# An expert layer's hidden activations produced transposed, with the first-layer weights as the stationary operand

### What does this kernel compute?

```python
def _L1_ffn_ref(x, router_w, w1, w2, w3):      # 8 experts, top 2, 128 channels, hidden width 341
    flat = x.reshape(-1, C)
    probs = jax.nn.softmax(flat @ router_w.T, axis=-1)
    topk_probs, topk_idx = jax.lax.top_k(probs, TOP_K)
    ...
    h1 = jnp.einsum('nc,ehc->neh', flat, w1)
    h3 = jnp.einsum('nc,ehc->neh', flat, w3)
    h = jax.nn.silu(h1) * h3
    y = jnp.einsum('neh,ech->nec', h, w2)
    out = jnp.einsum('ne,nec->nc', gates, y)
```

### Which lines change?

W1 and W3 of the slot's expert are copied one slot ahead into a double buffer `WS`, W1 by ScalarE and W3 by VectorE. The weights are now the stationary operand, in three chunks of the hidden width (128, 128 and 85 columns), and the transposed rows the moving one, so that the hidden activations come out of both products transposed. The three transposes and the copy after them go. SiLU and the product run over 384 columns in place of 341. ScalarE and VectorE each read the packed expert numbers at the start of a group, as TensorE did and still does. The second layer's product follows the first layer's in the loop as before.

```diff
-        SH = XT[:, 0:2 * HID].rearrange("p (a h) -> p a h", a=2)
-        HH = X[:].rearrange("p t c -> p (t c)")[:, 0:2 * HID].rearrange("p (a h) -> p a h", a=2)
+        HP3 = P * len(HC)
+        SH = XT[:, 0:2 * HP3].rearrange("p (a h) -> p a h", a=2)
+        WS = XBC[:].rearrange("p m t -> p (m t)")[:, 0:4 * HID].rearrange("p (a w h) -> p a w h", a=2, w=2)
...
+        def experts_of(eng, t):
+            packed = eng.value_load(TBI[0:1, 1, bass.ds(t, 1)], min_val=0, max_val=E ** DIGITS - 1)
+            return [packed // E ** j % E for j in range(DIGITS)]
...
-            def hidden(n, par, expert, between):
+            def hidden(n, par, between):
                 pe.wait_ge(s("gxt_ready"), n)
-                cols = bass.ds(expert * HID, HID)
-                mm(pX[:, 512 * par:512 * par + HID], GXT[:, par, :], W1[:, cols], start=True, stop=True).then_inc(s("h1_ps"), 1)
+                pe.wait_ge(s("w1_ready"), n)
+                for k, (h0, hn) in enumerate(HC):
+                    last = mm(pX[0:hn, 512 * par + P * k:512 * par + P * k + P], WS[:, par, 0, h0:h0 + hn], GXT[:, par, :], start=True, stop=True, skip_group_check=True)
+                last.then_inc(s("h1_ps"), 1)
                 between()
-                mm(pY[:, 512 * par:512 * par + HID], GXT[:, par, :], W3[:, cols], start=True, stop=True).then_inc(s("h3_ps"), 1)
-
-            def hidden_T(n, par):
+                pe.wait_ge(s("w3_ready"), n)
+                for k, (h0, hn) in enumerate(HC):
+                    last = mm(pY[0:hn, 512 * par + P * k:512 * par + P * k + P], WS[:, par, 1, h0:h0 + hn], GXT[:, par, :], start=True, stop=True, skip_group_check=True)
+                last.then_inc(s("h3_ps"), 1)
+
+            def result(n, par, expert):
                 pe.wait_ge(s("hh_ready"), n)
-                if not (isinstance(n, int) and n == 1):
-                    pe.wait_ge(s("hT_ready"), n - 1)
-                for k, (h0, hn) in enumerate(HC):
-                    last = nc.tensor.transpose(pc[0:hn, P * k:P * k + P], HH[:, par, h0:h0 + hn], ident[:])
-                last.then_inc(s("hT_ps"), 1)
...
+            def weights(par, expert):                                  # ScalarE
+                A(WS[:, par, 0, :], W1[:, bass.ds(expert * HID, HID)], ACT.Copy).then_inc(s("w1_ready"), 1)
...
             def group(t):                                              # ScalarE
+                experts = experts_of(act, t)
                 for j in range(GROUP):
                     if not (isinstance(t, int) and t + j == SLOTS - 1):
+                        weights((j + 1) % 2, experts[j + 2])
                         rows_T(t + j + 2, (j + 1) % 2)
                     silu(t + j + 1, j % 2)
...
-                tt(HH[:, par, :], SH[:, par, :], pY[:, 512 * par:512 * par + HID], ALU.mult).then_inc(s("hh_ready"), 1)
-
-            def turned(n, par):
-                dve.wait_ge(s("hT_ps"), n)
-                v.tensor_copy(HT[:, par].rearrange("p k t -> p (k t)"), pc[:, 0:P * len(HC)]).then_inc(s("hT_ready"), 1)
+                tt(HT[:, par].rearrange("p k t -> p (k t)"), SH[:, par, :], pY[:, 512 * par:512 * par + HP3], ALU.mult).then_inc(s("hh_ready"), 1)
+
+            def weights(par, expert):                                  # VectorE
+                v.tensor_copy(WS[:, par, 1, :], W3[:, bass.ds(expert * HID, HID)]).then_inc(s("w3_ready"), 1)
...
             def group(t):                                              # VectorE
+                experts = experts_of(dve, t)
                 for j in range(GROUP):
-                    if not (isinstance(t, int) and t + j == 0):
-                        turned(t + j, (j - 1) % 2)
+                    if not (isinstance(t, int) and t + j == SLOTS - 1):
+                        weights((j + 1) % 2, experts[j + 2])
                     gated(t + j + 1, j % 2)
                     take_gates(t, j)
```

More of the change, by code:

```diff
@@ L509, in x_T @@
                 nc.tensor.transpose(pa[:, 0:P], GX[:, j, 0:C], ident[:]).then_inc(s("gxt_ps"), 1)
-            def experts_of(t):
-                packed = pe.value_load(TBI[0:1, 1, bass.ds(t, 1)], min_val=0, max_val=E ** DIGITS - 1)
-                return [packed // E ** j % E for j in range(DIGITS)]
-            def hidden(n, par, expert, between):
+            def hidden(n, par, between):
                 pe.wait_ge(s("gxt_ready"), n)
-                cols = bass.ds(expert * HID, HID)
-                mm(pX[:, 512 * par:512 * par + HID], GXT[:, par, :], W1[:, cols], start=True, stop=True).then_inc(s("h1_ps"), 1)
+                pe.wait_ge(s("w1_ready"), n)
+                for k, (h0, hn) in enumerate(HC):
+                    last = mm(pX[0:hn, 512 * par + P * k:512 * par + P * k + P], WS[:, par, 0, h0:h0 + hn], GXT[:, par, :], start=True, stop=True, skip_group_check=True)
+                last.then_inc(s("h1_ps"), 1)
                 between()
-                mm(pY[:, 512 * par:512 * par + HID], GXT[:, par, :], W3[:, cols], start=True, stop=True).then_inc(s("h3_ps"), 1)
-            def hidden_T(n, par):
-                pe.wait_ge(s("hh_ready"), n)
-                if not (isinstance(n, int) and n == 1):
-                    pe.wait_ge(s("hT_ready"), n - 1)
-                for k, (h0, hn) in enumerate(HC):
-                    last = nc.tensor.transpose(pc[0:hn, P * k:P * k + P], HH[:, par, h0:h0 + hn], ident[:])
-                last.then_inc(s("hT_ps"), 1)
-            def result(n, par, expert):
-                pe.wait_ge(s("hT_ready"), n)
+                pe.wait_ge(s("w3_ready"), n)
[3 more added lines that the diff above has]
+            def result(n, par, expert):
+                pe.wait_ge(s("hh_ready"), n)
                 if not isinstance(n, int) or n > 2:
@@ L541, in group @@
             def group(t):
-                experts = experts_of(t)
+                experts = experts_of(pe, t)
                 for j in range(GROUP):
@@ L546, in between @@
                             x_T(t, j + 1)
-                        if not (isinstance(t, int) and t + j == 0):
[L548 to L551, removed]
+                    hidden(t + j + 1, j % 2, between)
+                    if not (isinstance(t, int) and t + j == 0):
+                        result(t + j, (j - 1) % 2, experts[j])
             x_T(0, 0)
@@ L556, in _ @@
             group(SLOTS - GROUP)
[L557 to L560, removed]
+            result(SLOTS, 1, experts_of(pe, SLOTS)[0])
         @block.scalar
@@ L706, in rows_T @@
                 A(GXT[:, par, :], pa[:, 0:P], ACT.Copy).then_inc(s("gxt_ready"), 1)
+            def weights(par, expert):
+                A(WS[:, par, 0, :], W1[:, bass.ds(expert * HID, HID)], ACT.Copy).then_inc(s("w1_ready"), 1)
             def silu(n, par):
                 act.wait_ge(s("h1_ps"), n)
-                A(SH[:, par, :], pX[:, 512 * par:512 * par + HID], ACT.Silu).then_inc(s("silu_ready"), 1)
+                A(SH[:, par, :], pX[:, 512 * par:512 * par + HP3], ACT.Silu).then_inc(s("silu_ready"), 1)
             def gate(t, j):
@@ L731, in _ @@
             A(SS[:], SS[:], ACT.Silu)
+            act.wait_ge(s("experts_loaded"), 16 * 5)
+            act.wait_ge(s("table_ready"), 1)
+            weights(0, experts_of(act, 0)[1])
             rows_T(1, 0)
@@ L1245, in _ @@
             then(stt(TB[:, 2, :], TB[:, 0, :], float(REGION), TB[:, 1, :], ALU.mult, ALU.add))
-            then(ts(EXPERT[:, 2:2 + SLOTS], TB[:, 0, :], float(E - 1), None, ALU.min))
+            then(ts(EXPERT[:, 1:1 + SLOTS], TB[:, 0, :], float(E - 1), None, ALU.min))
             then(v.tensor_copy(DIGS[:], EXPERT[:, DIGITS - 1:DIGITS + SLOTS]))
@@ L1271, in group @@
             def group(t):
+                experts = experts_of(dve, t)
                 for j in range(GROUP):
-                    if not (isinstance(t, int) and t + j == 0):
-                        turned(t + j, (j - 1) % 2)
+                    if not (isinstance(t, int) and t + j == SLOTS - 1):
+                        weights((j + 1) % 2, experts[j + 2])
                     gated(t + j + 1, j % 2)
                     take_gates(t, j)
+            dve.wait_ge(s("experts_loaded"), 16 * 5)
+            dve.wait_ge(s("table_ready"), 1)
+            weights(0, experts_of(dve, 0)[1])
             group(0)
@@ L1280, in _ @@
             group(SLOTS - GROUP)
-            turned(SLOTS, 1)
             for b in range(TILES // NT):
```

### Where does the old version spend its time?

How to read it: one execution, slowest core, us unless ns; L and a number is a source line. 1 busy time by engine, 2 the same in 40 slices (tenths; PEclk the granted TensorE clock), 3 DMA queues, 4 the chain that set the end, 5 groups by cost and what they waited for, 6 DMA issues and landing times.

```text
span 1273.4 us, 28242 instructions
## 1 busy us (share of the span) xinstructions
PE 1108.5 (87%) x7784; PEld 963.3 (76%) x7785; DVE 866.5 (68%) x2843; ACT 702.8 (55%) x1748; POOL 601.8 (47%) x860
## 2 busy tenths in 40 slices
PE   3899999999999999999999998872399999999950
PEld 2689889888888888888888888762288888888740
DVE  2578887888877887887888777754255555555534
ACT  1576776667767677676666666622144444444420
POOL 7123342564565466556457465555444444444320
PEclk8999999999999999999999999875699999999975
DMA  7100000001001001001000000001222222222249
GB/s 216 28 1 26 10 2 26 18 16 37 17 13 39 8 23 39 10 23 39 5 22 15 18 12 14 12 11 34 55 59 58 58 58 58 58 58 58 57 119 305
DMA packets 73174, 55.21 MB, mean 43 GB/s; under 512 B 9797, under 2 KB 67693, under 8 KB 73069
## 3 DMA queue, kind: packets, MB, share of 16 engines
q1 hardware_dynamic: 55437, 32.15, 9.6%
q0 software_dynamic: 8448, 17.45, 4.3%
q10 hardware_dynamic: 9184, 4.33, 1.2%
HBM read 31.21 MB, written 23.22 MB: 43 GB/s over the span
## 4 chain that ended last, share of the span: by engine, by line
PE 53%; DVE 14%; POOL 12%; issue 12%; ACT 5%; DMA 2%; SPq 1%; POOLq 0%; DVEq 0%; ACTq 0%
PE pX L520 6%; PE pY L522 6%; PE pc L371 5%; PE pa L427 4%; PE pb L537 4%; PE pd L537 4%; PE pc L529 4%; POOL rows_by_expert L896 3%; DVE CV L1020 2%; PE pY L333 2%; ACT PR L613 2%; POOL st L878 2%; DVE NM L1041 2%; PE pc L375 1%; PE pa L382 1%
## 5 line engine op out<-in xcount | busy, mean ns | idle before, releaser
L908 POOL DMA_INDIRECT results_by_choice<-YE,DIX x136 | 130.5, 960 | 190.7 <-ACT YE L719 178.4
L1261 DVE COPY V<-pc 128x384 f32<-128x384 f32 x136 | 75.8, 558 | 133.4 <-PE pc L529 132.1
L896 POOL DMA_INDIRECT rows_by_expert<-XA,SL x128 | 142.3, 1112 | 38.0 <-issue 28.1
L371 PEld LDWEIGHTS pc<-XDT,M 128*128 128x128 f32 x1024 | 130.1, 200 | 17.9 <-issue 13.4
L1020 DVE SCALAR_TENSOR_TENSOR CV<-XBC,cw,CV 128x256 f32<-128x256 f32 x288 | 140.5, 540 | 0.2 <-issue 0.2
L371 PE MATMUL pc<-XDT,M 128*128 128x64 f32 x1024 | 127.7, 280 | 10.7 <-DVE OFF L998 10.0
L427 PE MATMUL pa<-V,PT 128*128 128x128 f32 x1024 | 128.1, 278 | 3.6 <-DVE XDT L1077 3.5
L839 POOL TENSOR_TENSOR YG<-Y,SZ 128x256 f32<-128x256 f32 x64 | 46.5, 726 | 172.2 <-DVE Y L1062 170.0
L427 PEld LDWEIGHTS pa<-V,PT 128*128 128x128 f32 x1024 | 120.0, 192 | 9.6 <-issue 5.7
L520 PE MATMUL pX<-W,TA 128*128 x272 | 104.4, 465 | 0.9 <-ACT TA L706 0.7
L522 PE MATMUL pY<-W,TA 128*128 x272 | 101.1, 454 | 0.0
(11 more groups left out here) (250 smaller groups left out, 2902.9 us busy)
## 6 DMA issues: line engine op xcount, KB each, us to landing
GX<-rows_by_expert SPq DMA_DIRECT2D x136, 65.0 KB
XT<-in_xT_dram SPq DMA_DIRECT2D x8, 512.0 KB, 3.9
X<-in_x_dram SPq DMA_DIRECT2D x16, 256.0 KB, 3.0
W<-results_by_choice SPq DMA_DIRECT2D x8, 512.0 KB, 8.7
out_dram<-T ACTq DMA_DIRECT2D x8, 512.0 KB, 7.3
results_by_choice<-YE,DIX POOLq DMA_INDIRECT x136, 2.2
rows_by_expert<-XA,SL POOLq DMA_INDIRECT x128
W<-in_w1T_dram SPq DMA_DIRECT2D x1, 1364.0 KB
```

Source lines behind the costliest of these rows:

```text
L371: mm(pc[:, 64 * h:64 * h + 64], M[:, h, :], XDT[:, e % 2, HD * h:HD * h + 64], start=h == 0, stop=False, skip_group_check=True)
L896: g.indirect_dma_start(xg, bass.IndirectOffsetOnAxis(ap=SL[:, j // NT, j % NT:j % NT + 1], axis=0), XA[:, j // NT, j % NT, :], None).then_ ...
L908: g.indirect_dma_start(yg, bass.IndirectOffsetOnAxis(ap=DIX[:, j, :], axis=0), YE[:, j, :], None).then_inc(s(f"ye{j}_scattered"), 16)
```

### What were the times without the change?

| what | value |
|---|---|
| median of 3 runs | 1275.35 us (1275.05 to 1277.6) |
| profiled execution | 1275.21 us, span 1273.4 us |
| busy share of the span | PE 87%, DVE 68%, ACT 55%, POOL 47% |
| 1030 to 1130 us (within the expert stage) | PE busy 100.00 us, DVE 52.24, ACT 43.65, POOL 42.22; granted clock 1.00 |
| 1220 to 1273 us (the end) | PE busy 5.85 us; DMA share 0.87 |
| ScalarE: copy of transposed rows (L706) / gating (L719) | 278 ns / 368 ns |
| VectorE: product with SiLU (L1257) | 511 ns |
| first W1 product of a group of four slots | 0.66 or 0.67 us in the chain, against 0.57 or 0.58 in the other slots |

### What was expected?

TensorE was taken to bound the 136-slot expert stage: 0.33 us of transposes less 0.20 for products saves 0.13 a slot, 17.7 us, plus about 1.5 at the loop's end, giving 1256 us, range 1250 to 1268.

### Faster or slower?

Run time went down by 1.7%.

The changed kernel takes 1254.64 us (median of 4 runs, 1253.03 to 1256.52), the kernel before in the same comparison 1276.23 us: a ratio of 0.9832, 95% interval 0.9818 to 0.9847, or 21.6 us less. The profiled executions stand at 1254.9 us (span 1253.1) against 1275.21 (span 1273.4), 20.3 us less.

A forecast was written before the change was run, and what follows sets the result against it.

The forecast's parts named there:

- TensorE's pass time in the 136 slots: Expert stage: TensorE's passes set the pace; a slot falls from 2.25 to 2.12 us, 17.7 us over 136 slots.
- the two first-layer products: First layer on TensorE: each product goes from 0.57 to 0.67 us, together growing 0.20 us a slot.
- The copies of W1 and W3: ScalarE and VectorE: copies run a slot ahead, latency covered, and the engines' work fits into 2.12 us a slot.
- The copy on ScalarE: ScalarE, each slot: copy of 341 columns, estimated from its SiLU of the same width at 0.45 us.
- its main danger: Group starts or scatters: expert-number reads wait or VectorE's copies delay GpSimd; a 2.4 us slot gives about 1292 us; slower 0.10.
- the extra time at the start of each group: First slot of each group of four in the expert stage: 0.10 us longer, counted in the 2.28 us average before.
- The end of the loop: After the last slot: one transposition, its copy and a product go, about 1.5 us gained.
- nothing move outside the stage: Rest of the kernel, outside the expert stage: no change in time.

### Why was the prediction right, and what it had not seen?

- **The main cause is TensorE's pass time in the 136 slots, as forecast.** The prediction took TensorE as the engine that sets the pace and added up its passes. A slot within a group fell from 2.25 to 2.11 us; the prediction had 2.12. With three transposes put back into the changed kernel, for which nothing waited, it took 1294.74 us and a slot 2.44; with two of the three transposes taken out of the kernel before and every wait kept, a slot within a group there fell to 2.04. Passes count here, round trips do not.
- **The change gives back part of what it removes.** The transposes are 0.33 us of a slot. In exchange the two first-layer products grew from 0.57 to 0.67 us each: three chunks of 128 moving columns twice over, in place of 341 columns twice. The time of a pass goes with its moving columns (0.29 us for 341, 0.11 for 128), and the 85-wide last chunk of the weights moves 128 columns too: its two passes take 0.22 us in the chain, a third of the 0.67. The net averages 0.146 us a slot, 19 us between the W1 products of slots 5 and 136; the prediction had 0.13 from rounded rows, 17.7 us for all slots.
- **The copies of W1 and W3 are free, as forecast.** The prediction let them run a slot ahead on ScalarE and VectorE. With both of them and the reading of the expert numbers left out of the loop, the kernel took 1256.03 us, against 1254.64 with them, and four slots 8.45 us against 8.44. The copy on ScalarE, estimated at 0.45 us, takes 0.50, and the work of a slot there 1.64 us for a forecast of 1.6; VectorE has 1.22 us of work a slot, with under 1.4 forecast. The prediction named as its main danger that the two engines read the expert numbers themselves at each group's start and wait for them, or that VectorE's copies hold up GpSimd's scatters. Both engines do idle there (0.22 us on ScalarE, about 0.93 on VectorE), but the copies end before TensorE needs the weights; a scatter takes 957 ns, and took 960 before.
- **What the prediction missed: the extra time at the start of each group.** It listed the first slot of four as 0.10 us longer and left that unchanged. It went from 0.09 to 0.01 on average, in 31 of the 34 groups, worth 2.4 us. The cause is that the first product of a group no longer needs an address that TensorE has just read from the table: its operands stand in fixed buffers, and the first address that depends on the read is that of the second layer, 1.45 us later (1101.01 to 1102.46). With only the group's first W1 product of the kernel before set to a fixed address, the extra time vanished, the slots from the 5th to the 136th took 2.8 us less and the kernel 1272.6 us against 1277.2. The Trainium skill ("Advanced Engine Details and Errata", Sequencer Loop) says that a control instruction starts executing on the sequencer and that other engine instructions can be read and queued meanwhile. The traces fit this: with products at fixed addresses ahead of the dependent one no delay shows (0.01 us), and with two transposes less in each slot of the kernel before the extra time grew to 0.30 us. That the queued work is what hides the delay is argued, not shown by a run of its own.
- **Also missed: a single stall.** TensorE idles 2.0 us once, around slots 120 and 121, where the kernel before loses 0.28. With the slower passes beside it, that takes back 1.9 of the 2.4 us from the group starts. That these two terms, neither of them forecast, nearly cancel is luck: with only one of them the traced gain of 20.3 us would have been 17.9 or 22.2, against a forecast of about 19.
- **The end of the loop**, with one transposition, its copy and a product less after the last slot, gave 1.2 us, forecast 1.5. The prediction had nothing move outside the stage; in the traced runs the stage's first transposition started 0.5 us later.

### What carries over to other kernels?

When one engine is the chain without a gap, count its passes: a transposition that nothing waits for costs as much here as one on a round trip (0.33 us for three), and work moved to engines with room, a slot ahead, was free. Before swapping the stationary and the moving operand, round the chunked side up (341 to 384 columns), since every chunk is paid in full. Where a loop reads its addresses from a table, let the first instructions after the read be ones with fixed addresses.

### What did the runs show of the hardware that was not expected?

The copy of W3 on VectorE takes 0.33 us in most slots and about 0.5 in many first slots of a group. Two such neighbours in the timeline of the changed kernel (start us, us, what):

```profile
940.98 0.96 POOL L910 DMA_INDIRECT results_by_choice<-YE,DIX  x1 [1.25 <-ACT YE L716]
941.52 0.55 DVE L1263 COPY XBC<-W 128x341 f32 x1 [0.94 <-issue]
942.65 0.33 DVE L1263 COPY XBC<-W 128x341 f32 x1
943.02 0.96 POOL L910 DMA_INDIRECT results_by_choice<-YE,DIX  x1 [1.09 <-ACT YE L716]
```

The long one runs beside the end of GpSimd's scatter, the short one ends before the scatter begins. Overlap alone does not decide it: another copy of the changed kernel, which ran from 0.46 to 0.80 us after the start of a scatter, took 0.34. No run tested it, and it cost nothing here. The Trainium skill ("GPSIMD Engine Reference", Key points) says that GpSimd shares its SBUF interfaces with VectorE and contends with VectorE instructions in a 2-port mode or with two SBUF inputs. The slow copies could be such contention; no run here shows that they are.

GpSimd pauses once, for about 4 us, before its 114th scatter to `results_by_choice`, in the kernel before (4.0 us), in the changed one (3.9), without the copies (3.9) and in the other three traced kernels (3.8 to 4.1). In the changed kernel ScalarE then waits 2.5 us for something that the profile can't name, and TensorE loses 2.0 us in all; without the copies ScalarE waits 2.9 and TensorE still loses 1.3. With the transposes put back ScalarE waits 2.7; the three traces with the old loop have no such wait of ScalarE. The copies are thus not needed for it; what causes either pause stays open.
